# Attention and experts in one launch: four PSUM banks for the transposed scores, two for the scores of the maximum, and the small jobs dealt out anew

## The diff under test

PSUM has eight banks. Of the six that attention uses for scores, psT gets four (`psE`, one for each head of the group) and the maximum two (`psS`, one pair). The four transposed products of a step are made in one go at its start and wait for the exponentials of the step before; the products of the maximum follow in two pairs, one right after the scores, the other after the values and the first jobs. Job R ends in one copy of psM to a new tile `mx`; the four small copies into `Qs` of a group of heads now read `mx`, and each is made after another exponential of this step or the next. The jobs are dealt anew over the steps, V has two buffers and both its jobs are made a batch ahead, and the third load of the context moves earlier. The slots of the norms, the gates and the weight split move with the jobs. GpSimd's subtraction of a weight split is cut into four pieces, and its order in a batch changes.

```diff
-JOBS = [(["T0n"], ["T1n"]), (["Q0n"], ["K0n"]), (["R1"], []), (["K1n"], ["Q1n"]), (["N3p"], ["V1"]), (["M1p"], ["N0"]),
-        (["R2"], []), (["O0p"], ["O1p"]), ([], ["V0n"]), (["N1"], ["M0"]), (["R3"], []), (["U0p"], ["U1p"]), (["Lp"], []),
-        (["N2"], []), (["R0n"], []), (["Pp"], [])]
-AHEAD = ["T0n", "T1n", "Q0n", "K0n", "K1n", "Q1n", "V0n", "R0n"]
-
-
-NORM_SLOTS = [(4, 0), (4, 2), (5, 0), (5, 2)]
-H2_SLOTS = [(9, 2), (9, 3), (10, 0), (10, 1)]
-GATE_SLOTS = [(12, 3), (13, 2), (13, 3), (14, 0), (14, 1), (14, 2), (14, 3), (15, 0)]
-
-SPLITS = [(2, 1), (2, 3), (6, 0), (6, 2), (10, 1), (10, 3), (13, 1), (13, 3)]
+JOBS = [(["T0n"], ["T1n"]), (["N3p"], ["Q0n"]), (["R1"], ["K0n"]), (["M1p"], ["K1n"]), ([], ["Q1n"]), (["N0"], ["O0p"]),
+        (["R2"], ["O1p"]), ([], ["V0n"]), ([], ["U0p"]), (["U1p"], ["Lp"]), (["R3"], ["N1"]), (["M0"], ["V1n"]), ([], []),
+        ([], ["N2"]), (["R0n"], []), (["Pp"], [])]
+AHEAD = ["T0n", "T1n", "Q0n", "K0n", "K1n", "Q1n", "V0n", "V1n", "R0n"]
+
+
+NORM_SLOTS = [(2, 1), (2, 3), (3, 1), (3, 3)]
+H2_SLOTS = [(7, 2), (7, 3), (8, 0), (8, 1)]
+GATE_SLOTS = [(10, 1), (11, 1), (11, 3), (12, 1), (12, 3), (13, 1), (13, 3), (14, 3)]
+
+PUT_STEPS = [14, 2, 6, 10]
+PUT_SLOTS = [(0, 2), (0, 3), (1, 1), (1, 2)]
+
+SPLITS = [(4, 0), (4, 2), (7, 0), (7, 2), (11, 0), (11, 2), (13, 0), (13, 2)]
 FIRST, MID, LAST, TAIL = range(4)
...
 
-        psMax = ctx.enter_context(nc.psum_tensor("psMax", [P, 4, 512], F32))
-        psT = ctx.enter_context(nc.psum_tensor("psT", [P, 2, 512], F32))
+        six = ctx.enter_context(nc.psum_tensor("six", [P, 6, 512], F32))
+        psS, psE = six[:, 0:2, :], six[:, 2:6, :]
+        psMax, psT = six[:, 0:4, :], six[:, 4:6, :]
         psO = ctx.enter_context(nc.psum_tensor("psO", [P, 512], F32))
         psM = ctx.enter_context(nc.psum_tensor("psM", [P, 512], F32))
 
...
                 if par == 1:
-                    wait(pe, max_rd, 4 * (NP * b + pair) + qt - 1)
+                    wait(pe, max_rd, 4 * (NP * b + pair) + qt)
                 rows = slice(64 * par, 64 * par + ROWS)
-                last = nc.tensor.matmul(psMax[:, 2 * (qt % 2) + par, :],
+                last = nc.tensor.matmul(psS[:, par, :],
                                         Qs[rows, q, pair, qt * P:(qt + 1) * P].bitcast(F32R),
                                         Ks[rows, q, pair, :].bitcast(F32R), start=True, stop=True)
                 if par == 0:
...
                 g, kt = j // QT, j % QT
                 if kt == 0 and hh == 0:
 
-                    pe.wait_ge(job_rd, number(b, kind, f"R{g}") + 1 if g else put_before(b, kind))
-                wait(pe, exp_rd, G * (STEPS * b + j) + hh - 1)
+                    pe.wait_ge(mput, 4 * (NG * b + g + 1))
+                wait(pe, exp_rd, G * (STEPS * b + j) + hh + 1 - G)
                 rows = slice(64 * (hh % 2), 64 * (hh % 2) + ROWS)
-                nc.tensor.matmul(psT[:, hh % 2, :],
+                nc.tensor.matmul(psE[:, hh, :],
                                  Ks[rows, q, 2 * g + hh // 2, kt * P:(kt + 1) * P].bitcast(F32R),
                                  Qs[rows, q, 2 * g + hh // 2, :].bitcast(F32R), start=True, stop=True).then_inc(st_mm, 1)
 
-            def values(b, j):
+            def values(b, j, q):
 
                 g, kt = j // QT, j % QT
                 pe.wait_ge(exp_rd, G * (STEPS * b + j) + G)
                 if kt == 0:
                     wait(pe, o_copy, NG * b + g)
                 for hh in range(G):
-                    last = nc.tensor.matmul(psO[32 * hh:32 * hh + 32, :], V[:, kt, g * G + hh, :],
+                    last = nc.tensor.matmul(psO[32 * hh:32 * hh + 32, :], V[:, q, kt, g * G + hh, :],
                                             probs[:, j % 2, hh, :], start=(kt == 0), stop=(kt == QT - 1))
                 last.then_inc(pv_mm, 1)
 
             def job(b, kind, name, q, n=None):
                 n = number(b, kind, name) if n is None else n
                 wait(pe, job_rd, n)
-                context = cT[:, 1 - q if name[-1] == "n" else q, :, :]
+                context = cT[:, 1 - q, :, :]
                 what = name[0]
                 if what == "T":
                     k = int(name[1])
...
-                    scores_t(b, kind, j, 0, q)
+                    for hh in range(G):
+                        scores_t(b, kind, j, hh, q)
                     if ahead:
-                        scores_max(pb, pair % NP, qt, 1, pq)
-                    scores_t(b, kind, j, 1, q)
-                    if ahead:
-                        scores_max(pb, pair % NP, qt, 0, pq)
+                        for par in (1, 0):
+                            scores_max(pb, pair % NP, qt, par, pq)
                     if j > 0:
-                        values(b, j - 1)
+                        values(b, j - 1, q)
                     elif kind != FIRST:
-                        values(b - 1, STEPS - 1)
+                        values(b - 1, STEPS - 1, 1 - q)
                     for name in amid:
                         job(b, kind, name, q)
-                    scores_t(b, kind, j, 2, q)
                     if ahead:
-                        scores_max(pb, pair % NP, qt + 1, 1, pq)
-                    scores_t(b, kind, j, 3, q)
-                    if ahead:
-                        scores_max(pb, pair % NP, qt + 1, 0, pq)
+                        for par in (1, 0):
+                            scores_max(pb, pair % NP, qt + 1, par, pq)
                     for name in after:
...
                 act.wait_ge(st_mm, G * n + hh + 1)
-                nc.scalar.activation(probs[:, j % 2, hh, :], psT[:, hh % 2, :], ACT.Exp,
+                nc.scalar.activation(probs[:, j % 2, hh, :], psE[:, hh, :], ACT.Exp,
                                      scale=SCALE).then_inc(exp_rd, 1)
 
...
-                if what not in "TQKVUM":
+                if what not in "TQKVUMR":
                     return
                 act.wait_ge(job_mm, n + 1)
...
                     nc.scalar.copy(h2T[:, i, :], psM[:, :]).then_inc(job_rd, 1)
+                elif what == "R":
+                    nb = b + 1 if name[-1] == "n" else b
+                    wait(act, mput, 4 * (NG * nb + i - 1))
+                    nc.scalar.copy(mx[:, i % 2, :], psM[:, :]).then_inc(job_rd, 1)
                 elif what == "M":
                     nc.scalar.copy(oN[:, i, :], psM[:, :]).then_inc(job_rd, 1)
...
 
-            def put_max(b, kind, name, q, pl, n=None):
-
-                n = number(b, kind, name) if n is None else n
-                g = int(name[1])
-                if pl == 0:
-                    act.wait_ge(job_mm, n + 1)
-                for par in range(2):
-                    r, m = 64 * par + MAXR, 32 * (2 * par + pl)
-                    last = nc.scalar.copy(Qs[r:r + 2, 1 - q if name[-1] == "n" else q, 2 * g + pl, :].bitcast(F32R),
-                                          psM[m:m + 2, :])
-                if pl == 1:
-                    last.then_inc(job_rd, 1)
+            def put_max(b, g, k, q, ready):
+
+                par, pl = k // 2, k % 2
+                act.wait_ge(job_rd, ready)
+                r, m = 64 * par + MAXR, 32 * (2 * par + pl)
+                nc.scalar.copy(Qs[r:r + 2, q, 2 * g + pl, :].bitcast(F32R),
+                               mx[m:m + 2, g % 2, :]).then_inc(mput, 1)
 
             def split(e, c, half):
 
...
                             for name in amid:
-                                job(b, kind, name)
-                        if hh in (1, 3):
-                            for name in amid:
-                                if name[0] == "R":
-                                    put_max(b, kind, name, q, hh // 2)
+                                job(b, kind, name, q)
+                        for s in range(2):
+                            if (s, hh) in PUT_SLOTS and j - s in PUT_STEPS and (j - s != 14 or kind != LAST):
+                                g = PUT_STEPS.index(j - s)
+                                ready = number(b, kind, "R0n" if g == 0 else f"R{g}") + 1
+                                put_max(b + (1 if g == 0 else 0), g, PUT_SLOTS.index((s, hh)), 1 - q if g == 0 else q, ready)
                         if (j, hh) in SPLITS:
                             split(b, *divmod(SPLITS.index((j, hh)), 2))
-                        if (j, hh) == (13, 0) and kind != FIRST:
+                        if (j, hh) == (10, 3) and kind != FIRST:
                             gate(b)
                     for name in after:
-                        job(b, kind, name)
+                        job(b, kind, name, q)
 
...
                 both = negmax[:, g % 2, :].rearrange("p (r c) -> p r c", r=2)
-                v.tensor_reduce(both[:, :, QT * (pair % 2) + qt], psMax[:, 2 * (qt % 2):2 * (qt % 2) + 2, :], AX, ALU.max,
+                v.tensor_reduce(both[:, :, QT * (pair % 2) + qt], psS[:, :, :], AX, ALU.max,
                                 negate=True).then_inc(max_rd, 1)
 
```

(42 more changed lines are left out.)

## What the kernel has to compute

```python
q, k, v = heads(layernorm(x) @ Wq.T), heads(ctx @ Wk.T), heads(ctx @ Wv.T)
attn = softmax(where(mask, q @ k.T / sqrt(16), -inf))      # per batch and head: 512 x 512
x = x + merge(attn @ v) @ Wo.T
h = layernorm(x).reshape(4096, 256)
gates = softmax(h @ Wg)                                    # the best two of 8 experts, a capacity of 2048 each
ye = gelu(xe @ W1 + b1) @ W2 + b2                          # xe: the tokens gathered for each expert
x = x + sum of the two experts' rows, weighted by their gates
```

## Where the time went without the edit

| what | value |
| --- | --- |
| time, median of three runs (lowest to highest) | 1383.91 us (1378.1 to 1386.07) |
| time of the profiled execution | 1381.07 us |
| its span | 1379.4 us |
| TensorE (PE) busy | 1150.0 us, 83% |
| VectorE (DVE) busy | 770.9 us, 56% |
| ScalarE (ACT) busy | 640.4 us, 46% |
| GpSimd (POOL) busy | 559.5 us, 41% |

### Profiler output for the unedited kernel

How to read it: one execution, slowest core, us unless ns; L and a number is a source line. 1 busy time by engine, 2 the same in 40 slices (tenths; PEclk the granted TensorE clock), 3 DMA queues, 4 the chain that set the end, 5 groups by cost and what they waited for, 6 DMA issues and landing times.

```text
span 1379.4 us, 23899 instructions
## 1 busy us (share of the span) xinstructions
PE 1150.0 (83%) x6434; PEld 728.1 (53%) x6435; DVE 770.9 (56%) x1507; ACT 640.4 (46%) x1201; POOL 559.5 (41%) x630
## 2 busy tenths in 40 slices
PE   3288888888887888788888861599999999999996
PEld 1133334343343343343333431488888988888986
DVE  2355556566566566566566434255555555555654
ACT  2056566556556665655576620233333333333332
POOL 4113132432433343414324243355555555555553
PEclk9577788798797996976887965799999999999999
DMA  7565393483563853934926756125355344222220
GB/s 185 73 112 105 115 162 124 97 182 121 110 125 124 144 141 100 165 116 90 174 100 237 274 180 218 24 40 145 81 125 125 77 95 103 37 37 38 38 38 5
DMA packets 69274, 157.94 MB, mean 114 GB/s; under 512 B 12308, under 2 KB 30620, under 8 KB 66868
## 3 DMA queue, kind: packets, MB, share of 16 engines
q1 hardware_dynamic: 34020, 73.90, 27.1%
q0 software_dynamic: 33888, 77.94, 21.3%
q10 hardware_dynamic: 1296, 5.24, 1.0%
HBM read 79.98 MB, written 52.61 MB: 96 GB/s over the span
## 4 chain that ended last, share of the span: by engine, by line
PE 64%; DVE 11%; DMA 7%; ACT 6%; issue 5%; DVEq 3%; SPq 1%; POOL 1%; POOLq 0%; ACTq 0%
PE psMax L658 14%; PE psT L635 12%; PE psO L491 9%; PE psT L480 7%; PE psM L512 5%; DMA xR<-x 4%; PE psMax L646 4%; DVE negmax L849 3%; PE psM L542 2%; PE psMax L466 2%; ACT probs L702 2%; PE psM L518 2%; DMA out<-y,meta_in 1%; DMA Qs<-zrows 1%; PE psM L553 1%
## 5 line engine op out<-in xcount | busy, mean ns | idle before, releaser
L849 DVE TENSOR_REDUCE negmax<-psMax 128x2 f32<-128x1024 f32 x256 | 311.2, 1222 | 146.8 <-PE psMax L466 143.5
L702 ACT ACTIVATE probs<-psT 128x512 f32<-128x512 f32 x512 | 281.6, 599 | 132.6 <-PE psT L480 129.1
L480 PE MATMUL psT<-Qs,Ks 51*128 51x512 f32 x512 | 234.4, 530 | 65.3 <-ACT probs L702 63.5
L466 PE MATMUL psMax<-Ks,Qs 51*128 51x512 f32 x512 | 226.2, 540 | 23.7 <-DMA Qs<-zrows 19.8
L635 PE MATMUL psT<-Ws,XT 128*128 x852 | 229.9, 405 | 2.5 <-DVE XT L1129 1.3
L658 PE MATMUL psMax<-Ws,hT 128*128 x1704 | 218.2, 284 | 6.7 <-DVE hT L1141 6.4
L658 PEld LDWEIGHTS psMax<-Ws,hT 128*128 128x128 f32 x1704 | 205.3, 188 | 9.9 <-issue 9.9
L480 PEld LDWEIGHTS psT<-Qs,Ks 51*128 51x128 f32 x512 | 95.9, 216 | 186.5 <-ACT probs L702 122.6
L491 PE MATMUL psO<-probs,V 128*32 128x512 f32 x1024 | 182.0, 792 | 1.2 <-ACT probs L702 1.2
L816 ACT CAST hT<-psMax 128x512 fp32r<-128x512 f32 x142 | 76.4, 590 | 227.6 <-PE psMax L646 227.6
L635 PEld LDWEIGHTS psT<-Ws,XT 128*128 128x128 f32 x852 | 151.4, 190 | 29.4 <-issue 3.1
(11 more groups left out here) (161 smaller groups left out, 1322.0 us busy)
## 6 DMA issues: line engine op xcount, KB each, us to landing
wparts<-wsplit POOLq DMA_DIRECT2D x32, 1024.0 KB, 5.3
raw<-W POOLq DMA_DIRECT2D x32, 512.0 KB, 6.0
Ws<-wparts SPq DMA_DIRECT2D x16, 1024.0 KB
Ws<-wparts SPq DMA_DIRECT2D x32, 512.0 KB
Qs<-Qhi SPq DMA_DIRECT2D x32, 256.0 KB
Ks<-Khi SPq DMA_DIRECT2D x32, 256.0 KB
xA<-x SPq DMA_DIRECT2D x9, 512.0 KB, 3.6
cT<-ctxT SPq DMA_DIRECT2D x8, 512.0 KB, 15.3
```

The lines of the kernel that those rows point to most:

```text
L466: last = nc.tensor.matmul(psMax[:, 2 * (qt % 2) + par, :], Qs[rows, q, pair, qt * P:(qt + 1) * P].bitcast(F32R), Ks[rows, q, pair, :].bitc ...
L480: nc.tensor.matmul(psT[:, hh % 2, :], Ks[rows, q, 2 * g + hh // 2, kt * P:(kt + 1) * P].bitcast(F32R), Qs[rows, q, 2 * g + hh // 2, :].bit ...
L702: nc.scalar.activation(probs[:, j % 2, hh, :], psT[:, hh % 2, :], ACT.Exp, scale=SCALE).then_inc(exp_rd, 1)
L849: v.tensor_reduce(both[:, :, QT * (pair % 2) + qt], psMax[:, 2 * (qt % 2):2 * (qt % 2) + 2, :], AX, ALU.max, negate=True).then_inc(max_rd, 1)
```

## On the chip

The edit cost 4.1% of the run time.

The changed kernel took 1437.89 us (1433.34 to 1448.01) beside 1382.56 us for the kernel before: 1.0412 times the time before, with a 95% interval of 1.0346 to 1.0478. It is 55 us slower. (The table of the kernel before has the median of three runs, 1383.91 us; with a fourth it is 1382.56.) The profiled execution took 1435.58 us, its span is 1434.1 us.

What follows compares the result with a forecast made beforehand. TensorE was taken as the engine the others follow in attention. About 64 us of waits and 25 of busy time gained, less 16 for the maximum's banks and 3 for copies and earlier V1: net about 70, to 1314 us (1262 to 1362).

Steps and rivals of the forecast that it cites:

- the gain of the four banks and the spread copies: Attention: TensorE's waits for exponentials to empty psT, 8.0 us a batch, all go: about 64 us over eight batches.
- the price of leaving the maximum two: Attention scores: each pair of the maximum's products waits for the reduction before it, 1223 ns, mostly hidden; 16 us given back.
- its way to the other side: Attention: the maximum's two banks tie TensorE to VectorE, whose other work joins the chain; about 1425 us, slower 0.10.
- the 6.0 that it gives for a step: Attention step, slower case: two reductions, two hand-overs of 0.5 us, other work about 1.3 us; 6.0 us instead of 5.7.
- the exception: Attention: values product or scores hide most reduction waits, except where VectorE is behind with gate work; 2 us a batch.
- fewer stops go with a higher clock: Attention: if TensorE's clock rises from 0.83 to 0.87, some 3 us of a batch's busy time go, about 25 us.
- the bunched waits: Attention: TensorE's waits for exponentials, 35.0 us in 400, bunch where ScalarE makes job R's four small copies between two exponentials.

## Review

### Why the prediction was wrong

The forecast was a gain of about 70 us, to 1314 us, with 1262 to 1362 as its range. The kernel took 1437.89 us, 55 us more than before.

**The main cause is a load that came to be needed too soon.** The rows of `x` for the residual sum are loaded by SyncE behind all the staging of Q and K, and land some 18 us after their issue. Before, four steps of the batch lay between the last staged job and the sum; the new dealing leaves one. VectorE then stood 105.9 us before the addition in one execution (13.8 before), and TensorE waited 101.7 us behind it. With the load put at the head of the queue and nothing else changed, the changed kernel took 1329.42 us instead of 1437.89: the late load costs 108.5 us. The same move in the kernel before gave 1379.14 us beside 1381.72, within its uncertainty. In the other direction, the kernel before with the sum moved two steps nearer to its load took 1435.18 us, 53.5 more. The prediction's sum has no term for any transfer: it went through the waits of TensorE as they were and never asked of a moved job how far its inputs were from it. The page of before had the warning, in the chain that ended last:

```profile
PE psMax L658 14%; PE psT L635 12%; PE psO L491 9%; PE psT L480 7%; PE psM L512 5%; DMA xR<-x 4%; PE psMax L646 4%; DVE negmax L849 3%; PE psM L542 2%; PE psMax L466 2%; ACT probs L702 2%; PE psM L518 2%; DMA out<-y,meta_in 1%; DMA Qs<-zrows 1%; PE psM L553 1%
```

That is 4% of 1379 us, or 55 us. It was no time to be won, as the early load in the kernel before shows (under 3 us), but a transfer that already stands in the chain has little room to be needed sooner.

**The four banks were the wrong credit.** The prediction took all the waits for exponentials, about 64 us in eight batches, as the gain of the four banks and the spread copies, and 16 us as the price of leaving the maximum two. With the banks and the order of the products alone on the kernel before (load early) the time rose from 1379.14 to 1418.78 us; with the old banks put back into the new dealing it fell from 1329.42 to 1292.18. Either way the exchange costs 37 to 40 us (banks and order together; they were not tried apart). With the banks alone the waits for exponentials fell by 23.1 us and not by 64, and waits for the reduction rose from 3.8 to 54.5 us, more than three times the price that was set. Besides the waits, TensorE's busy time rose by 15 to 18 us with the exchange, at a lower mean granted clock (0.866 to 0.858, and 0.901 to 0.890 in the new dealing). The timeline of the kernel after shows how the waits for the reduction come about, here where VectorE has gate work to do:

```profile
551.63 1.23 DVE L849 TENSOR_REDUCE negmax<-six 128x2 f32<-128x1024 f32 x1 [1.98 <-PE six L470]
...
552.90 0.50 PE L470 MATMUL six<-Ks,Qs 51*128 51x512 f32 x2 [0.33 <-DVE negmax L849]
552.95 0.19 DVE L925 TENSOR_REDUCE col<-small 128x4 f32<-128x32 f32 x1
...
553.48 0.19 DVE L951 SCALAR_TENSOR_TENSOR small<-choice,small 128x32 f32<-128x32 f32 x1
...
553.94 1.23 DVE L849 TENSOR_REDUCE negmax<-six 128x2 f32<-128x1024 f32 x1 [0.27 <-issue]
...
555.22 0.49 PE L470 MATMUL six<-Ks,Qs 51*128 51x512 f32 x2 [0.45 <-DVE negmax L849]
...
555.90 1.23 DVE L849 TENSOR_REDUCE negmax<-six 128x2 f32<-128x1024 f32 x1
...
557.18 0.50 PE L470 MATMUL six<-Ks,Qs 51*128 51x512 f32 x2 [0.47 <-DVE negmax L849]
```

Each pair of products starts as a reduction ends, and each reduction waits for its pair or for the gate work in front of it. With four banks one pair fills while the other is reduced, and the wait was 3.8 us in the whole trace. The prediction named this coupling as its way to the other side, at about 1425 us, and gave slower 0.10. The banks alone came to 1419, 0.31 us a step, so the mechanism was right and the size came out; but two reductions of 1.22 us, two hand-overs of 0.5 and 1.3 us of other work, the terms that it names, add up to 4.7 us and not to the 6.0 that it gives for a step, so the size was partly luck. In the forecast the coupling was the exception: the values product or the scores were to hide the reduction except behind gate work, for 2 us a batch, where 54.5 us in eight batches are 6.8. Gate work is the smaller part of it. Counted over the timeline of the kernel after, by what VectorE does in the 1.6 to 3.2 us ahead of a wait, 9 to 11 of the 53.6 us that TensorE waits there for the reduction stand behind gate work; 13 us stand behind the residual sum and its statistics, 13 to 15 behind other work of VectorE, and 14 to 18 have only reductions in front of them.

**The new dealing, credited with nothing, was the gain.** With the load early and the old banks the rest of the change (jobs and slots dealt anew, spread copies, V a batch ahead, GpSimd's order and pieces) took 1292.18 us, 87 us less than the kernel before with the early load. In the two profiled executions, 1376.8 and 1287.7 us, half of that is idle time of TensorE (230.3 to 186.2 us) and half its busy time (1146.5 to 1101.5 us), at a mean granted clock of 0.866 and 0.901. Of the waits, those for exponentials went from 63.9 to 31.4 us with no bank touched, more than the banks bring; of the busy time, the values product went from 182.1 to 156.8 us. The forecast that fewer stops go with a higher clock, for 25 us, was right in direction, but it was tied to the wrong part of the change: with the banks alone the clock fell.

The prediction's reason for the bunched waits, ScalarE's four small copies of the row maximum between two exponentials, was half of what stands there. The kernel before makes two of them between two exponentials, and in two of the four steps with copies a cast of the weight split right behind them:

```profile
506.24 1.16 ACT L741 CAST Qs<-psM 2x512 fp32r<-2x512 f32 x2 [0.76 <-PE psM L526]
...
507.42 0.62 ACT L752 CAST wsplit<-raw 128x512 fp32r<-128x512 f32 x1
...
508.06 1.09 ACT L702 ACTIVATE probs<-psT 128x512 f32<-128x512 f32 x2
...
508.71 0.49 PE L480 MATMUL psT<-Qs,Ks 51*128 51x512 f32 x1 [1.84 <-ACT probs L702]
```

Counted over its timeline, by what ScalarE does from 0.6 to 2 us ahead of a wait, 42 to 44 of its 63.5 us of waits for exponentials stand behind copies with such a cast beside them, and 7 behind copies alone. One copy and spread small copies alone, with the casts left where they were, on the kernel before with the early load, took 1408.56 us, 29 more. The change also moves the casts, half of them to steps without copies and the others beside single ones, and with the new dealing and the old banks waits behind copies and a cast together are 2 to 6 of 31.4 us. That makes the place of the casts a candidate, but no run moves them alone: which part of the dealing brings the 87 us stays open.

The sum by runs, from the kernel before with the early load: 1379.1 us, less 87.0 for the dealing, plus 37.2 for the banks, plus 108.5 for the late load, is 1437.8. These are differences along one row of kernels, so they have to add up; that the steps are real shows in the other runs, where the exchange of banks on the old dealing cost 39.6 us and a sum nearer to its load 53.5. That the first correction alone gives 1329 us, inside the range, doesn't make the reasoning right: of the two terms that carried the forecast, the banks (64 less 16) had the wrong sign, and the 25 us of busy time came from a part that the sum left out.

### What to carry to other kernels

When jobs are moved, list for each what it reads and how far the issue of that transfer now lies ahead of it; the time that counts is from issue to landing in this queue, here 18 us, and a load that depends on nothing new can be issued at the queue's head (here worth 108.5 us where it had come to be late, and under 3 us where it had not). When banks are moved from one pair of engines to another, price the giving side as well: a buffer that hides a wait doesn't show up in the waits until it is gone (3.8 us with four banks, 53.6 to 57.6 with two). And a change of several parts is best timed in parts: here one part gave 87 us and two others took back 146.

### What the runs showed of the hardware

The 512 KB load of xR landed 15.5 us (median) after its issue behind the staging in the kernel before, and 3.7 us after it (3.3 to 17.3) at the head of the queue. In the changed kernel it was 18.2 us behind the staging and 9.8 us (8.0 to 20.6) at the head.

GpSimd's subtraction of the weight split holds up small VectorE instructions. In the kernel before, one of them, of a kind that takes 0.185 us in the median, took 2.21 us and ended just as the subtraction did:

```profile
524.74 2.35 POOL L1218 TENSOR_TENSOR wsplit<-raw,wsplit 128x1024 fp32r<-128x1024 f32 x1 [9.28 <-ACT wsplit L752]
524.91 2.21 DVE L858 CAST npad<-negmax 128x16 fp32r<-128x16 f32 x1 [0.16 <-issue]
```

Of the 64 instructions of this kind and the one after it (L860), seven took 2.18 to 2.23 us, and each of the seven ended within 0.05 us of a subtraction. After, with the subtraction in four pieces of 729 ns and in other slots, the longest are 0.54 us (L858) and 0.62 us (L860). The Trainium skill's page "SBUF — State Buffer", in the section "SBUF: two separate sides", says that VectorE and GpSimd share a pair of ports, and that a GpSimd instruction and a VectorE instruction that needs the pair (in a 2-port mode, or with two inputs in SBUF) don't split it: whoever starts first holds it for the whole instruction. The trace agrees for L860, which reads two tiles in SBUF, with 2.23 us beside 2.35; L858 reads one, and no run shows in which mode. The cutting costs GpSimd 0.56 us each time (4 times 0.729 less 2.353), and what it brings by itself wasn't tried.
